# Two cross-attention layers: the first layer's probabilities by stacked products in place of transposes

## The chip, the core and the metric

The kernel runs on one core of a Trainium2 chip. The metric is the device time of one execution in microseconds. It is compared between kernels as the median of several executions.

## The reference, cut to what matters

Two cross-attention layers follow each other on x (8 batches, 512 tokens, 640 channels; 20 heads of 32). The context has 77 rows of 1024 channels for each batch. In layer 0 all 77 rows are text. Everything is float32.

```python
# layer 0 (for each batch and head)
q, k, v = x @ Wq.T, ctx @ Wk.T, ctx @ Wv.T
p = softmax(q @ k.T / sqrt(32))             # 512 x 77
x = (p @ v) @ Wo.T + bo + x
# layer 1: 73 text rows, 4 ip rows
q, k, v = x @ Wq, text @ Wk, text @ Wv
p = softmax(q @ k.T / sqrt(32))             # 512 x 73
sem = l2norm(p @ text) @ l2norm(ip).T       # 512 x 4
p_ip = softmax(q @ (ip @ Wk_ip).T / sqrt(32) + 0.5 * sem) * mask
out = (p @ v + p_ip @ (ip @ Wv_ip)) @ Wo + bo + x
```

## The kernel before, in words

`context_block` runs first (to about 167 us of the span): keys, values and Gram matrices of the context for all batches, written to DRAM. `attention_block` then walks 17 halves n = 0 to 16. Half n holds batch n of layer 0 (n below 8) or batch n-8 of layer 1. A half has ten slots. In slots 0 to 4 TensorE does one query projection each (15 products of 128x512), in slots 5 to 9 one output projection each of the half before (15 products too). Softmax work is laid over the slots by lags: a "unit" i (0 to 9) is half of a head group g = i // 2 (four heads, 128 channels; five groups). The unit's scores (`scores`, six products of 128x308 into `s_ps`) stand in slot i + 1.

float32 accuracy comes from splits into a rounded part and a rest: `x_hl`, `q_hl`, `o_hl`, `key_bd` and the weights have two planes, and a product runs three passes (hi.hi, lo.hi, hi.lo). ScalarE writes the hi plane (`split_x_hi` L963, `q_hl` L997, `evac_o` L1026), and the rest is taken by VectorE, or for x by GpSimd (`split_x_lo` L814).

In layer 0 a unit goes as follows before the change. The scores lie with tokens on the partitions. VectorE takes the row maximum and subtracts it (L1052, L1054), ScalarE takes the exponential (L994), VectorE sums over keys and inverts (L1060, L1072), GpSimd multiplies (`normalise` L822, 128x616). The probabilities must then stand with keys on the partitions for the product with the values: TensorE transposes them, eight 128x96 blocks a unit (`transposes` L1221, into `t_ps`), in slot i + 4, ScalarE copies them to `pT` (L985), and `values_product` (L1256) follows in an even slot.

There is no planner. Each engine has its own program, and the order in it is the order of the calls in its `half` function; `schedule` calls it for the halves, with two hardware loops. An engine takes its instructions strictly in this order, so an instruction that waits for a semaphore holds all behind it. SyncE issues all DMAs of the attention part: `load_keys` (four DMAs a group), `load_x`, `load_res`, `store_out`, `load_values`, in layer 1 `place_ip` (four small DMAs a group that put transposed ip probabilities as rows 96 to 99 into `pT`), and around the change of layers `load_w1`, which brings layer 1's split weights by output column block c, as soon as the last layer 0 projection of that block is done.

## Time and profile before

| | us |
|---|---|
| median of 3 executions (1264.2 to 1268.33) | 1265.66 |
| the profiled execution | 1263.7 |
| its span, first to last instruction | 1261.9 |
| PE busy in the span | 1232.8 |
| DVE, ACT, POOL busy | 750.5, 630.4, 445.9 |

The granted TensorE clock is 0.997 of full speed, so all of the span is at the upper of its two levels. The half n = 0 lies at about 167 to 209 us, the halves 1 to 7 follow at one every 57.5 us, layer 1 from about 612 us on. In the rows, PE is TensorE's products, PEld its weight loads, DVE VectorE, ACT ScalarE, POOL GpSimd, SPq the queue of DMAs that SyncE issues. `a_` ahead of a name is the attention block's tile.

### The profile page before, as it was taken

The numbers are of one execution on the slowest core, as the hardware profiler recorded it, in microseconds if no ns is written. First come the engines' busy times: TensorE is split into PE (matmuls) and PEld (weight loads), VectorE is DVE, ScalarE is ACT, GpSimd is POOL, SyncE is SP. The second block draws the span as 40 slices with busy tenths as digits, with TensorE's granted clock in tenths as the row PEclk, the third lists the DMA queues.
The fourth block names the chain that finished last, engine by engine and source line by source line (L and its number), as shares of the span: only waits on it lengthen the run. The fifth ranks groups of instructions, "written<-read, shape, count | busy, mean of one in ns | idle before, by whom it ended". The sixth has DMA issues, their size and how long they took to land.

```text
span 1261.9 us, 23618 instructions
## 1 busy us (share of the span) xinstructions
PE 1232.8 (98%) x7742; PEld 1029.9 (82%) x7742; DVE 750.5 (59%) x1363; ACT 630.4 (50%) x2013; POOL 445.9 (35%) x391
## 2 busy tenths in 40 slices
...
DMA packets 105354, 123.08 MB, mean 98 GB/s; under 512 B 43579, under 2 KB 69163, under 8 KB 104975
## 3 DMA queue, kind: packets, MB, share of 16 engines
...
q8 instruction: 61, 1.00, 0.3%
...
## 4 chain that ended last, share of the span: by engine, by line
PE 68%; issue 16%; POOL 10%; ACT 2%; DVE 2%; DMA 1%; SPq 1%; POOLq 0%; DVEq 0%; ACTq 0%
PE a_proj_ps L1279 30%; PE a_t_ps L1221 8%; PE a_s_ps L1198 8%; PE ups L495 6%; PE ups L498 6%; POOL a_rnorm L830 5%; PE a_o_ps L1256 5%; POOL x_hl L814 2%; PE a_g_ps L1237 2%; PE a_t_ps L1237 2%; POOL a_e L822 2%; ACT a_e L1012 1%; PE mps L572 1%; PE a_s_ps L1279 1%; POOL a_dot L833 1%
## 5 line engine op out<-in xcount | busy, mean ns | idle before, releaser
L822 POOL TENSOR_TENSOR a_e<-a_e,a_den 128x616 f32<-128x616 f32 (+1 forms) x160 | 191.2, 1195 | 579.3 <-DVE a_den L1072 579.3
L1279 PE MATMUL a_proj_ps<-x_hl,wq_hl 128*128 128x512 f32 x1200 | 304.9, 398 | 1.4 <-PEq L139 1.4
L1279 PE MATMUL a_proj_ps<-a_o_hl,wo_hl 128*128 128x512 f32 x1155 | 293.4, 399 | 1.4 <-DVE a_o_hl L1038 1.4
L1279 PEld LDWEIGHTS a_proj_ps<-x_hl,wq_hl 128*128 128x128 f32 x1200 | 216.8, 188 | 59.3 <-issue 15.1
L1279 PEld LDWEIGHTS a_proj_ps<-a_o_hl,wo_hl 128*128 128x128 f32 x1155 | 209.8, 189 | 55.3 <-issue 14.3
L985 ACT ACTIVATE a_pT<-a_t_ps 96x1024 f32<-96x1024 f32 x160 | 163.4, 1021 | 150.4 <-PE a_t_ps L1221 87.8
L1012 ACT ACTIVATE a_e<-a_s_ps,a_row_max 128x73 f32<-128x73 f32 x640 | 194.2, 337 | 0.0
L1198 PE MATMUL a_s_ps<-a_key_bd,a_q_hl 128*128 128x308 f32 x960 | 174.3, 317 | 4.5 <-issue 2.1
L1221 PEld LDWEIGHTS a_t_ps<-a_ident,a_e 128*96 128x96 f32 x1280 | 141.7, 126 | 41.0 <-issue 30.2
L1221 PE MATMUL a_t_ps<-a_ident,a_e 128*96 128x128 f32 x1280 | 167.4, 274 | 2.1 <-ACT a_pT L985 2.1
L1198 PEld LDWEIGHTS a_s_ps<-a_key_bd,a_q_hl 128*128 128x128 f32 x960 | 139.4, 189 | 13.7 <-issue 8.7
L1012 ACT ACTIVATION_READ_ACCUMULATOR a_e<-a_s_ps,a_row_max 128x1 f32 x640 | 142.8, 223 | 0.0
L830 POOL TENSOR_TENSOR a_rnorm<-a_norm,a_neg_half 128x16 f32<-128x16 f32 x40 | 116.4, 2911 | 56.8 <-DVE a_norm L1095 56.2
L994 ACT ACTIVATE a_e<-a_e 128x616 f32<-128x616 f32 x80 | 57.5, 719 | 131.1 <-DVE a_e L1054 131.1
L1052 DVE TENSOR_REDUCE a_row_max<-a_s_ps 128x8 f32<-128x616 f32 x80 | 63.8, 798 | 79.3 <-PE a_s_ps L1198 79.2
L814 POOL TENSOR_TENSOR x_hl<-a_xraw,x_hl 128x512 fp32r<-128x512 f32 x75 | 96.3, 1284 | 0.0
L1256 PE MATMUL a_o_ps<-a_pT,a_val 96*32 96x512 f32 (+1 forms) x640 | 85.2, 604 | 8.4 <-issue 4.7
L1237 PEld LDWEIGHTS a_t_ps<-a_gm,a_pT 96*128 96x128 f32 x640 | 83.7, 191 | 9.1 <-ACT a_pT L985 2.7
L1237 PEld LDWEIGHTS a_g_ps<-a_gm,a_pT 96*128 96x128 f32 x640 | 83.1, 191 | 6.0 <-DVE a_prod L1084 0.2
L1060 DVE TENSOR_REDUCE a_den<-a_e 128x8 f32<-128x616 f32 x80 | 63.6, 795 | 40.1 <-ACT a_e L994 40.1
L1084 DVE TENSOR_TENSOR a_prod<-a_t_ps,a_e 128x308 f32<-128x308 f32 x80 | 38.3, 479 | 80.8 <-PE a_t_ps L1237 80.6
L1038 DVE TENSOR_TENSOR a_o_hl<-a_o_ps,a_o_hl 128x512 fp32r<-128x512 f32 x80 | 54.9, 686 | 51.9 <-ACT a_o_hl L1026 51.9
...
## 6 DMA issues: line engine op xcount, KB each, us to landing
...
a_key_bd<-keys SPq DMA_DIRECT2D x320, 19.2 KB, 2.2
```

The source lines that it names most:

```text
L495: return nc.tensor.matmul(bank[:, 0:HALF], w[:, a, k, m * P - c0:(m + 1) * P - c0], chl[:, b, k, h * HALF:(h + 1) * HALF], **flags)
L498: return nc.tensor.matmul(bank[0:n, 0:VC], chl[:, b, k, u[1] * P:u[1] * P + n], w[:, a, k, 0:VC], **flags)
L814: nc.gpsimd.tensor_tensor(x_hl[:, 1, k, :], xraw[(par * KC + k) % 2][:], x_hl[:, 0, k, :].bitcast(F32), ALU.subtract).then_inc(x_lo, 1)
L822: nc.gpsimd.tensor_tensor(v, v, r.unsqueeze(3).to_broadcast([P, 2, HG, keys_of(layer)]), ALU.mult).then_inc(prob_done, 1)
L830: nc.gpsimd.tensor_tensor(rnorm[:], norm2[:], neg_half[:], ALU.pow).then_inc(rnorm_done, 1)
L985: nc.scalar.activation(buf[0:WIN, 2 * hp:2 * hp + 2, :], t_ps[0:WIN], ACT.Copy).then_inc(t_copied, 1)
L1012: ex = nc.scalar.activation(e_v[g][:, 2 * tp + b, h, 0:L_TEXT], s_ps[:, b, h * L:h * L + L_TEXT], ACT.Exp, bias=row_max[:, k:k + 1], accum ...
L1198: mm = nc.tensor.matmul(s_ps[:, b, 0:GL], q_hl[:, a, g, t * P:(t + 1) * P], key_bd[:, w, g, :], start=(a == w == 0), stop=(a == 1))
L1221: mm = nc.tensor.transpose(t_ps[0:WIN, hh, t * P:(t + 1) * P], e[:, g, at:at + WIN], ident[:])
L1237: mm = nc.tensor.matmul(g_bank[hh][:, t, :], buf[0:WIN, 2 * hp + hh, t * P:(t + 1) * P], gm[0:WIN, mp, :], start=(t == 0), stop=(t == NT - ...
L1256: mm = nc.tensor.matmul(o_ps[h * D:(h + 1) * D, :], val[0:rows, at:at + D], buf[0:rows, h, :], start=True, stop=True, tile_position=(0, h ...
L1279: mm = nc.tensor.matmul(bank, w[:, a, k, c * P:(c + 1) * P], rhs[:, b, k, :], start=(k == 0 and a == b == 0), stop=(k == k_of - 1 and a == 1))
```

## The change

**First layer by stacked products.** The probabilities of layer 0 are no more transposed. They are computed a second time with keys on the partitions: `log_probs` multiplies a stack of 98 rows `k_st` (for one head: 32 rows of keys hi, 32 hi, 32 lo, two rows of ones) by `q_st` (32 rows of queries hi, 32 lo, 32 hi, and two "log rows" with minus the logarithm of the token's softmax sum, minus its maximum, as hi and lo). One product of 77x512 for a head gives the log of the probability (the three passes stand below each other in the contraction), two a unit, and ScalarE's copy to `pT` becomes an exponential (bias 2.0 as the code has it). `normalise` and the inverse go in layer 0. New in layer 0:

- the scale of the scores is put into layer 0's keys in `context_block`;
- the first pass stays (scores, maximum, difference, exponential, `key_sums`), since the sums are needed; `row_max` and `den` are kept for a whole group and two groups alternate;
- `log_guess`, `log_step` on ScalarE and `negative_lse` on GpSimd: the logarithm of the sums by a first guess from the bits and two corrections by the exponential (three ScalarE and seven GpSimd instructions of 128x16 a group, waiting for each other);
- `transpose_lse` on VectorE (128x512), then `place_lse` on SyncE: four small DMAs a group put the two log rows into `q_st`;
- `stack_from_pool`: eight DMAs a group issued by GpSimd (32x512 each) bring q hi and q lo into `q_st`, behind a one-element gate instruction that carries the waits; `stack_again` on SyncE, one DMA of 32x2048, for the second hi copy; `load_key_stack` on SyncE, six DMAs a batch;
- lags: layer 0's transposes stood in slot i + 4, the stacked products stand in slot i + 5; the values' product moves one slot later, to odd slots; the log of group g stands in slot 2g + 3 and its stack in slot 2g + 2 (`lse_unit`, `stack_unit`).

`q_st` holds two groups, so the stack of group g waits until the products of group g - 2 are done. `q_st` and `k_st` lie over the space of `e14`, the probabilities' tiles of groups 1 to 4, that layer 1 alone uses now.

**SyncE's first half.** Half n = 0 is no more made by the general `half` but by `opening_slot`: keys of three groups, the key stack's first part, two x tiles, and then by slot.

**Second layer's weights by inner block.** `load_w1` loads by contracted block k (all columns), so each load waits until all projections of layer 0's last batch are done, and the first layer 1 projection waits for all five.

The core of the diff:

```diff
-    PV_LAG = (6, 8)
+    T_LAG = (5, 4)
+    PV_LAG = (7, 8)
+    STACK = 3 * D + 2
+    KS_PARTS = ((0, 3), (3, G))
...
-        def load_w1(sp, i, c):
-            sp.wait_ge((qp_ready, op_ready)[i], G * (B - 1) + c + 1)
-            cols = slice(c * P, (c + 1) * P)
-            sp.dma_start((wq_hl, wo_hl)[i][:, :, :, cols].bitcast(F32), split_weights[i][:, :, :, cols]).then_inc(w1_in[c], 16)
+        def load_w1(sp, i, k):
+            sp.wait_ge((qp_ready, op_ready)[i], G * B)
+            sp.dma_start((wq_hl, wo_hl)[i][:, :, k].bitcast(F32), split_weights[i][:, :, k]).then_inc(w1_in[k], 16)
...
+        def load_key_stack(sp, m, part):
+            g0, g1 = KS_PARTS[part]
+            for r, hl in enumerate((0, 0, 1)):
+                src = keys[0].rearrange("g (h d) e b l -> d (g h) e b l", d=D)[:, HG * g0:HG * g1, hl, m]
+                dst = k_st[r * D:(r + 1) * D, g0:g1].rearrange("p g (h l) -> p (g h) l", l=L)
+                sp.dma_start(dst.bitcast(F32), src).then_inc(ks_in[part], 16)
+        def place_lse(sp, m, par, g, layer):
+            sp.wait_ge(lseT_done, G * m + g + 1)
+            rows = q_st[3 * D:STACK, (par * G + g) % 2].rearrange("p h (t q r) -> p (h t) q r", t=NT, r=BLK)
+            for q in range(P // BLK):
+                sp.dma_start(rows[:, :, q, :].bitcast(F32), pipT[q * BLK:q * BLK + 2]).then_inc(lse_in, 16)
...
+        def negative_lse(pool, m, par, g, layer):
+            ...
+            for step in range(2):
+                pool.wait_ge(log_exp, 3 * q + 2 + step)
+                tt(log_e, log_e, den[:, b], ALU.mult).then_inc(lse_step, 1)
+                pool.wait_ge(lse_step, 6 * q + 2 * step + 1)
+                tt(log_n, log_n, log_e, ALU.subtract).then_inc(lse_step, 1)
+            pool.wait_ge(lse_step, 6 * q + 4)
+            if not first(m, g):
+                pool.wait_ge(lseT_done, q)
+            tt(hi, by_head(row_max[:, b]), by_head(log_n), ALU.add).then_inc(lse_step, 1)
+            tt(log_e, row_max[:, b], log_n, ALU.add).then_inc(lse_step, 1)
+            pool.wait_ge(lse_step, 6 * q + 6)
+            tt(lo, by_head(log_e), hi.bitcast(F32), ALU.subtract).then_inc(lse_done, 1)
+        def stack_again(sp, m, par, g, layer):
+            ring = (par * G + g) % 2
+            sp.wait_ge(qs_hi[ring], stack_count(m, par, g))
+            sp.dma_start(q_st[2 * D:3 * D, ring].bitcast(F32), q_st[0:D, ring].bitcast(F32)).then_inc(qs_again[ring], 16)
+        def stack_from_pool(pool, m, par, g, layer):
+            pool.wait_ge(q_lo, G * m + g + 1)
+            if not (isinstance(m, int) and m == 0 and g < 2):
+                pool.wait_ge(t_ready, 10 * m + 2 * g - 2)
+            ...
+            nc.gpsimd.tensor_tensor(gate, gate, gate, ALU.mult).then_inc(gate_done, 1)
+            ring = (par * G + g) % 2
+            for r, landed in enumerate((qs_hi, qs_lo)):
+                for h in range(HG):
+                    pool.dma_start(q_st[r * D:(r + 1) * D, ring, h].bitcast(F32),
+                                   q_hl[h * D:(h + 1) * D, r, g].bitcast(F32)).then_inc(landed[ring], 16)
...
@@ gpsimd
-                    if u := s_unit(*a):
+                    if u := lse_unit(*a, lag=3):
+                        negative_lse(pool, *u)
+                    if u := stack_unit(*a):
+                        stack_from_pool(pool, *u)
+                    if (u := s_unit(*a)) and u[3] == 1:
                         normalise(pool, *u)
...
@@ scalar
+                    if u := lse_unit(*a, lag=3):
+                        log_guess(m, mp, g)
...
+                    if u := lse_unit(*a, lag=3):
+                        log_step(u[0], u[2])
...
+                        rows, what = ((L, ACT.Exp), (WIN, ACT.Copy))[layer]
+                        nc.scalar.activation(buf[0:rows, 2 * hp:2 * hp + 2, :], t_ps[0:rows], what,
...
@@ vector
+            def transpose_lse(m, mp, g, layer):
+                q = G * m + g
+                dve.wait_ge(lse_done, q + 1)
+                if not first(m, g):
+                    dve.wait_ge(lse_in, 16 * (P // BLK) * q)
+                nc.vector.transpose(pipT[:], lse_blocks).then_inc(lseT_done, 1)
...
@@ tensor
+            def log_probs(m, mp, i, layer):
+                if hp == 0:
+                    pe.wait_ge(qs_lo[ring], stack_count(m, mp, g))
+                    pe.wait_ge(qs_again[ring], again_count(m, mp, g))
+                    pe.wait_ge(lse_in, 16 * (P // BLK) * (G * m + g + 1))
...
+                for hh in range(2):
+                    h = 2 * hp + hh
+                    mm = nc.tensor.matmul(t_ps[0:L, hh, :], k_st[0:STACK, g, h * L:(h + 1) * L], q_st[0:STACK, ring, h, :],
+                                          start=True, stop=True)
...
-                if isinstance(n, int) and n == B:
-                    pe.wait_ge(w1_in[slot], 16)
+                if isinstance(n, int) and n == B and slot == 0:
+                    for k in range(KC):
+                        pe.wait_ge(w1_in[k], 16)
```

How the engines' orders move is shown at three places, all in an inner half of layer 0. GpSimd first, before: one slot of 5 to 9 and the start of the next (L822 is `normalise`, L814 is `split_x_lo`).

```order
L819 REGISTER_ALU
L822 TENSOR_TENSOR a_e<-a_e,a_den 128x616 [waits a_rden_done]
L813 REGISTER_ALU
L814 TENSOR_TENSOR x_hl<-a_xraw,x_hl 128x512 [waits a_x_hi]
L819 REGISTER_ALU
```

Now, slot 8 and the beginning of slot 9 (L908 is the gate, L912 the stack's DMAs, L865 `split_x_lo`, L884 and L886 the corrections of `negative_lse`):

```order
L905 REGISTER_ALU [waits a_q_lo]
L908 TENSOR_TENSOR a_pip<-a_pip 128x1 [waits a_gate_done,a_t_ready]
L912 DMA a_q_st<-a_q_hl 32x512 x8
L865 TENSOR_TENSOR x_hl<-a_xraw,x_hl 128x512 [waits a_x_hi]
L883 ISA
L884 TENSOR_TENSOR a_logit<-a_logit,a_den 128x16 [waits a_log_exp]
L885 ISA
L886 TENSOR_TENSOR a_logit<-a_logit 128x16 [waits a_lse_step]
L883 REGISTER_ALU
L884 TENSOR_TENSOR a_logit<-a_logit,a_den 128x16 [waits a_log_exp]
L885 REGISTER_ALU
L886 TENSOR_TENSOR a_logit<-a_logit 128x16 [waits a_lse_step]
```

Two large instructions a slot (one in slots 0 to 4) have become eight DMA issues every second slot and a chain of seven small ones, which three further rows (L891, L892, L894) complete, with the x rest (L865) in between.

TensorE, the same place. Before, two slots of 5 to 9 (L1256 values' product, L1221 transposes, L1198 scores, L1279 output projection):

```order
L1256 MATMUL a_o_ps<-a_pT,a_val 32x512 [waits a_o_lo,a_t_copied]
L1256 MATMUL a_o_ps<-a_pT,a_val 32x512 x3
L1221 MATMUL a_t_ps<-a_ident,a_e 96x128 [waits a_t_copied,a_prob_done]
L1221 MATMUL a_t_ps<-a_ident,a_e 96x128 x7
L1198 MATMUL a_s_ps<-a_key_bd,a_q_hl 128x308 [waits a_sub_done,a_q_lo]
L1198 MATMUL a_s_ps<-a_key_bd,a_q_hl 128x308 x5
L1279 MATMUL a_proj_ps<-a_o_hl,wo_hl 128x512 [waits a_y_out,a_o_lo]
L1279 MATMUL a_proj_ps<-a_o_hl,wo_hl 128x512 x14
```

Now (L1459 values' product, L1423 the stacked products, L1382 scores, L1483 projection):

```order
L1459 MATMUL a_o_ps<-a_pT,a_val 32x512 [waits a_o_lo,a_t_copied]
L1459 MATMUL a_o_ps<-a_pT,a_val 32x512 x3
L1423 MATMUL a_t_ps<-a_q_st,a_k_st 77x512 [waits a_lse_in,a_t_copied,a_qs_again1,a_qs_lo1]
L1423 MATMUL a_t_ps<-a_q_st,a_k_st 77x512
L1382 MATMUL a_s_ps<-a_key_bd,a_q_hl 128x308 [waits a_sub_done,a_key_in4,a_q_lo]
L1382 MATMUL a_s_ps<-a_key_bd,a_q_hl 128x308 x5
L1483 MATMUL a_proj_ps<-a_o_hl,wo_hl 128x512 [waits a_y_out,a_o_lo]
L1483 MATMUL a_proj_ps<-a_o_hl,wo_hl 128x512 x14
```

Eight transposes have become two products, and their wait is now for DMAs (`lse_in`, `qs_again`, `qs_lo`) in place of `prob_done`.

ScalarE, an odd slot of 5 to 9. Before (L1026 `evac_o`, L985 the copy to `pT`, L994 the exponential, L963 `split_x_hi`):

```order
L1026 ACTIVATE a_o_hl<-a_o_ps 128x512 [waits a_pv_ready]
L985 ACTIVATE a_pT<-a_t_ps 96x1024 [waits a_t_ready]
L993 REGISTER_ALU
L994 ACTIVATE a_e<-a_e 128x616 [waits a_sub_done]
L963 ACTIVATE x_hl<-a_xraw 128x512 [waits a_x_in0]
```

Now (L1158 and L1161 `log_guess`, L1197 `evac_o`, L1166 `log_step`, L1133 the exponential to `pT`, L1143 the first exponential, L1105 `split_x_hi`):

```order
L1158 ACTIVATE a_logit<-a_den,a_mask_log 128x16 [waits a_den_done,a_lse_done]
L1160 ISA
L1161 ACTIVATE a_logit<-a_logit 128x16 [waits a_log_exp]
L1197 ACTIVATE a_o_hl<-a_o_ps 128x512 [waits a_pv_ready]
L1165 ISA
L1166 ACTIVATE a_logit<-a_logit 128x16 [waits a_lse_step]
L1133 ACTIVATE a_pT<-a_t_ps,a_mask_log 77x1024 [waits a_t_ready]
L1142 REGISTER_ALU
L1143 ACTIVATE a_e<-a_e 128x616 [waits a_sub_done]
L1101 REGISTER_ALU
L1105 ACTIVATE x_hl<-a_xraw 128x512 [waits a_x_in1]
```

`log_step` waits for GpSimd's first correction, and all that stands below it waits with it.

## Rows read from the trace of the kernel before

**Rows 1.** The page: busy time, share of the span and instructions of each engine
```profile
PE 1232.8 (98%) x7742; PEld 1029.9 (82%) x7742; DVE 750.5 (59%) x1363; ACT 630.4 (50%) x2013; POOL 445.9 (35%) x391
```

**Rows 2.** Windows, half 2: stretch, length, PE, PEld, DVE, ACT, POOL busy, PEclk, DMA
```profile
255.90:313.30 57.40, 57.38 (x331) 45.06 (x330) 35.95 (x55) 25.94 (x36) 18.40 (x15) 1.00 0.26 80
```

**Rows 3.** Chain of waits: start, us, what (two halves apart)
```profile
255.87 3.45 PE a_proj_ps L1279 x15
...
370.78 3.45 PE a_proj_ps L1279 x15
```

**Rows 4.** Timeline of PE, two slots: start, us, line, operands
```profile
305.14 1.03 PE L1221 MATMUL a_t_ps<-a_ident,a_e 128*96 128x128 f32 x8
305.93 1.10 PE L1198 MATMUL a_s_ps<-a_key_bd,a_q_hl 128*128 128x308 f32 x6
306.87 3.60 PE L1279 MATMUL a_proj_ps<-a_o_hl,wo_hl 128*128 128x512 f32 x15
310.40 1.06 PE L1256 MATMUL a_o_ps<-a_pT,a_val 96*32 96x512 f32 x8
311.40 1.08 PE L1221 MATMUL a_t_ps<-a_ident,a_e 128*96 128x128 f32 x8
312.23 1.09 PE L1198 MATMUL a_s_ps<-a_key_bd,a_q_hl 128*128 128x308 f32 x6
```

**Rows 5.** Source line of GpSimd's DMA issues: min/median/max ns, first and last start
```profile
L235 POOL DMA_DIRECT2D raw<-L_WvT x2: 887/910/932, 15.8 to 40.5; - x2
...
L235 POOL DMA_DIRECT2D raw<-L_WkT x1: 1096/1096/1096, 14.7 to 14.7; - x1
...
L235 POOL DMA_DIRECT2D raw<-xT x1: 865/865/865, 119.2 to 119.2; - x1
```

**Rows 6.** Groups by line and form: busy, mean ns; idle before, releaser
```profile
L822 POOL TENSOR_TENSOR a_e<-a_e,a_den 128x616 f32<-128x616 f32 x80 | 97.3, 1217 | 299.7 <-DVE a_den L1072 299.7
L814 POOL TENSOR_TENSOR x_hl<-a_xraw,x_hl 128x512 fp32r<-128x512 f32 x75 | 96.3, 1284 | 0.0
L985 ACT ACTIVATE a_pT<-a_t_ps 96x1024 f32<-96x1024 f32 x160 | 163.4, 1021 | 150.4 <-PE a_t_ps L1221 87.8 <-PE a_o_ps L1256 62.6
L994 ACT ACTIVATE a_e<-a_e 128x616 f32<-128x616 f32 x80 | 57.5, 719 | 131.1 <-DVE a_e L1054 131.1
L1005 ACT ACTIVATE a_att<-a_s_ps 128x32 f32<-128x32 f32 x80 | 15.6, 195 | 43.6 <-DVE a_row_max L1050 43.5
L1125 DVE STREAM_TRANSPOSE a_pipT<-a_pip 128x512 f32<-128x512 f32 x40 | 28.5, 711 | 4.2
L963 ACT ACTIVATE x_hl<-a_xraw 128x512 fp32r<-128x512 f32 x75 | 48.0, 641 | 0.0
```

**Rows 7.** Timeline of GpSimd in layer 1: dependent instructions
```profile
804.67 0.30 POOL L833 TENSOR_TENSOR a_dot<-a_dot,a_rnorm 128x64 f32<-128x64 f32 x1
805.19 0.32 POOL L839 TENSOR_TENSOR a_logit<-a_att,a_dot 128x64 f32<-128x64 f32 x1 [0.23 <-POOL a_dot L833]
```

**Rows 8.** SyncE's queue, timeline: issues in layer 0 and at place_ip
```profile
309.87 2.85 SPq L777 DMA_DIRECT2D a_key_bd<-keys  x4
...
658.25 2.80 SPq L799 DMA_DIRECT2D a_pT<-a_pipT  x4
```

**Rows 9.** DMA issues: KB each, median us to landing
```profile
a_key_bd<-keys SPq DMA_DIRECT2D x320, 19.2 KB, 2.2
...
wo_hl<-split_weights SPq DMA_DIRECT2D x5, 640.0 KB, 5.4
```

**Rows 10.** Chain of waits: a landing of place_ip's DMA
```profile
660.41 4.08 DMA a_pT<-a_pipT
```

**Rows 11.** Timeline of PE at the opening, half 0 into half 1
```profile
177.87 3.61 PE L1279 MATMUL a_proj_ps<-x_hl,wq_hl 128*128 128x512 f32 x15
...
209.55 3.85 PE L1279 MATMUL a_proj_ps<-x_hl,wq_hl 128*128 128x512 f32 x15
213.24 1.04 PE L1221 MATMUL a_t_ps<-a_ident,a_e 128*96 128x128 f32 x8
```

269 lines of the change are left out of this document (193 added, 76 removed).

## The prediction, made before the changed kernel was run

> **What bounds the kernel now.** First the page's busy times [rows 1]: TensorE is busy 98% of the span, GpSimd 35%. Then the windows [rows 2]: half 2 of layer 0 has 57.38 us of TensorE in 57.40, VectorE 36, ScalarE 26, GpSimd 18.4. The chain of waits agrees: the same projection comes round in 370.78 - 255.87 = 114.91 us for two halves, 57.45 each [rows 3], and nothing but TensorE lies between. So in halves 1 to 7 a microsecond of TensorE saved is a microsecond won, as long as no other engine then needs more than TensorE for the same slots. GpSimd's idle time in layer 0 is what the change spends. A half is ten slots, so a pair of slots (one head group) takes 57.45 / 5 = 11.49 us.
>
> **TensorE.** The transposes of a unit take 305.93 - 305.14 = 0.79 us in one slot and 312.23 - 311.40 = 0.83 in the other, start to start [rows 4], mean 0.81. Two products of 512 columns replace them. Fifteen such products of the projections take 310.40 - 306.87 = 3.53 us with what follows, or 3.45 alone [rows 3], 0.23 each, so 0.46 a unit. That they use 98 rows by 77 columns instead of 128 by 128 is shown by no row; I take the same 0.23. Bounds: 0.16, as the scores' 0.94 for six products of 308 columns [rows 4], and 0.27, the values' product's 1.00 for four of 512 columns in the same group. A unit saves 0.35, a pair 0.70, a half 3.5. TensorE alone would need 10.79 a pair and 53.95 a half.
>
> **GpSimd, per pair.** `normalise` goes (2 x 1.22 [rows 6]). In come:
> - Eight issues of DMAs. Eleven issues by GpSimd stand in the trace; they hold the engine 0.85 to 0.93 us, the first 1.10 [rows 5]. All have 128 partitions and 640 or 1024 runs; the new ones have 32 partitions and 32 runs of 2 KB. The nearest row is xT with runs of 2 KB: 0.865. I take this, 6.9 us a pair. The cheap end is what SyncE needs for a DMA with one run a partition, 0.6 to 0.7 (2.85 / 4 and 2.80 / 4 [rows 8]); below that no row of such small pieces leads. The dear end is 1.10.
> - The gate, one element: 0.2.
> - `negative_lse`, seven instructions of 128x16. From 616 elements (1217 ns [rows 6]) to 64 (0.30 us [rows 7]) one element costs 1.66 ns, so 16 cost 0.22, seven 1.5. Four hand-overs on the same engine at up to 0.23 [rows 7], I take 0.15: 0.6. One trip to ScalarE and back: an exponential below the 0.195 of 128x32 [rows 6] and two hand-overs of 0.15: 0.5. Sum 2.6; bounds 1.9 and 3.3.
> - In slots 5 to 9 two x rests of 1.28 [rows 6], as before. In an odd slot the rest follows `negative_lse` and waits for `split_x_hi`, which on ScalarE stands behind `log_step`, the exponential to `pT` (1.02) and the first exponential (0.72) and takes 0.64 [rows 6]: 2.4 us after `log_step`, while GpSimd needs 1.7 for its last five instructions. Wait 0.6.
>
> Slots 0 to 4: 6.9 + 0.2 + 2.6 = 9.7 a pair, below TensorE's 10.79. Slots 5 to 9: 9.7 + 2.56 + 0.6 = 12.9 a pair, above it by 2.1, and there are 2.5 pairs. GpSimd can't work ahead: the stack of group g waits for the products of group g - 2, and what is behind it in GpSimd's order is the logarithm, for which `log_step` holds ScalarE (and with it the copy of `t_ps` that TensorE's next products need) and `transpose_lse` holds VectorE. So GpSimd's excess becomes TensorE's wait. The slack between is small: stack 7.1, log 2.6, transpose 0.7 [rows 6] and a hand-over 0.1, four DMAs on SyncE 2.8 [rows 8], landing 2.2 as `a_key_bd` [rows 9], then TensorE's products, scores, projection and next products 5.3: 20.8 us, against 2 x 10.79 = 21.6 for the two pairs that the two buffers allow. I take 0.5 us a half of slack. A half: 53.95 + 2.5 x 2.1 - 0.5 = 58.7 us, 1.3 more than before. Seven halves: +9.
>
> **The Trainium skill on these issues.** In rows 5 an issue holds GpSimd 0.87 us. "DMA: Bandwidth & Descriptors" (section "Latency and other measured facts") gives about 1 us to the first byte for a DMA issued by GpSimd, for the descriptors that its software writes, and about 0.6 for SyncE's. As an estimate by that page an issue is 1.0 us and the sum below is some 22 us higher; by the rows it is not.
>
> **The opening.** Half 0 has no output projections, so TensorE leaves it early: the projection of half 1's slot 0 runs from 209.55 to 213.24 [rows 11]. GpSimd is the bound there. The third projection ends at 177.87 + 3.45 = 181.3; `q_hl` and `log_guess` follow on ScalarE, so the first log starts at about 182.6. Then GpSimd's list: log 185.2, stack 192.3, log 194.9, x 196.2, stack 203.3, x 204.6, log 207.2, x 208.5, stack 215.6, x 216.9, log 219.5, x 220.8. The last three products of half 1's first projection wait for that last x rest, and end at 221.5 instead of 213.2: +8.3. SyncE's written-out first half only keeps its own loads out of the way of this.
>
> **The rest.** Half 8 still has five layer 0 units in its slots 0 to 4: -1.8. VectorE gets 0.7 a pair and loses two inverses, ScalarE gets three small ones; at 36 and 26 us of 58 both are covered, but for the ordered waits above. SyncE in a half: 20 key DMAs of 0.71, 20 of 0.70 for the log rows, about 26 others of 0.3 to 0.7: some 40 us of 58. If its cover goes, each log row lands later. The weights by inner block: five loads of 5.4 us [rows 9] at worst, the last issued in slot 8 of half 7, two slots (11 us) ahead of the first layer 1 projection; the other five have five slots. Cost 0; 5.4 if slot 8's issue is late. Layer 1 is otherwise as before.
>
> **Sum.** 9 + 8.3 - 1.8 = +15.5 on the profiled execution's 1263.7 gives 1279. The median of the runs is 2.0 above the profiled one, so I predict 1280. With d us for an issue, 8 d a pair, 2.5 pairs and seven halves and three stacks in the opening make 164 us per us of d: the change breaks even at d = 0.77. One us more in `negative_lse` is worth 20 us.
>
> **Rivals.**
> 1. *The issues are cheap, TensorE stays the bound (faster).* 32 runs against 640 could take less, and both large forms (640 and 1024 runs) differ by only 0.04, so the run count hardly shows; that speaks for a fixed part of about 0.8 and against this rival. At 0.6 to 0.74 the formula gives -28 to -5; TensorE's own floor is 7 x 3.5 + 1.8 = -26. So 1238 to 1259; at 0.68 it is 1249.
> 2. *Balance.* d = 0.80 or a log chain of 1.9 us leave +1 to +4 or so: 1262 to 1268.
> 3. *The log rows' way binds.* If the landing takes 4.1 us, as it once did next to other traffic [rows 10], the loop is 22.7 us for two pairs, 11.35 each, so slots 0 to 4 lose 0.56 a pair too and the slack goes: 2.5 x 0.56 + 0.5 = 1.9 a half, +13, 1293.
> 4. *The issues are dear.* At 1.10 [rows 5] slots 5 to 9 cost 14.8 a pair and slots 0 to 4 cost 11.6: +38 and +14 more, 1330. Only the first issue of the program was so long. That page's 1 us would be 1302 and belongs here.
>
> That the products don't replace the transposes can't be: the order has two for eight.
>
> **How the numbers follow.** The forecast (issues of 0.82 to 0.94, 1269 to 1292) has 0.38, rival 1 0.34, rival 2 0.12, rival 3 0.09, rival 4 0.07. This kernel's measurement tells about 0.3%, 4 us, from no change: faster is rival 1 with a little of its near side lost, 0.34; the same 0.12; slower 0.54. The range cuts the lowest part of rival 1 and rival 4 with the upper half of rival 3: 1243 to 1297. The forecast's own range is 1269 to 1292.
>
> **What would show it.** The group of GpSimd's DMA issues with 320 of them, near 0.87 us each; the idle time ahead of the stacked products, put down to the log rows' DMA or to `t_copied` and above 3 us a half; GpSimd over 90% busy in slots 5 to 9 and nearly without idle time in half 0; the projection of half 1's slot 0 ending near 221; two stacked products at 0.46 start to start. If GpSimd's issues are below 0.77 us, or if they hold the engine less than the record says, the sign is wrong. If the halves are 54 us long with issues of 0.87, the step on order (GpSimd's excess becomes TensorE's wait) has failed. If layer 1's halves change, I have missed something.

## The result, and the profile after

The changed kernel takes 1252.85 us (median of six runs, 1249.56 to 1256.26) against 1263.93 (1263.49 to 1268.33) for the kernel before, measured beside it: ratio 0.9905, 95% interval 0.9886 to 0.9924. It is about 1% faster. The prediction said 1280 us and, as the likeliest, slower.

The page of the kernel after, section 1 (busy time, share of the span, instructions), then the granted clock in 40 slices, and its most telling group of section 5 (busy, mean ns of one, idle before it):

```profile
PE 1212.0 (97%) x7262; PEld 995.7 (80%) x7262; DVE 764.0 (61%) x1324; ACT 659.0 (53%) x2133; POOL 576.8 (46%) x954
...
PEclk9999996999999999999999999999999999999988
...
L912 POOL DMA_DIRECT2D a_q_st<-a_q_hl x320 | 159.1, 504 | 8.3 <-issue 8.1
```

Against [rows 1], TensorE is busy 20.8 us less with 480 instructions fewer, and GpSimd 131 us more. The 320 new issues are there, but at a mean of 0.504 us, not 0.865. The timeline of GpSimd shows them and the log chain around them (start, us; "x8" is eight in a row), in the opening:

```profile
184.87 3.98 POOL L912 DMA_DIRECT2D a_q_st<-a_q_hl  x8
190.95 0.22 POOL L884 TENSOR_TENSOR a_logit<-a_logit,a_den 128x16 f32<-128x16 f32 x1 [2.10 <-ACT a_logit L1161]
...
192.90 0.23 POOL L894 TENSOR_TENSOR a_pip<-a_logit,a_pip 128x16 fp32r<-128x16 f32 x1
194.16 1.26 POOL L865 TENSOR_TENSOR x_hl<-a_xraw,x_hl 128x512 fp32r<-128x512 f32 x1 [1.04 <-ACT x_hl L1105]
195.39 0.19 POOL L908 TENSOR_TENSOR a_pip<-a_pip 128x1 f32<-128x1 f32 x1
```

Eight issues take 3.98 us, 0.498 each. The log chain takes 193.13 - 190.95 = 2.18 us, the x rest 1.26 behind a wait of 1.04, the gate 0.19.

The chain of waits, the same projection two halves apart, and the window of one half (columns as in [rows 2]):

```profile
261.59 3.42 PE a_proj_ps L1483 x15
...
314.77 3.42 PE a_proj_ps L1483 x15
...
367.94 3.42 PE a_proj_ps L1483 x15
```

```profile
267.48:320.66 53.18, 53.18 (x272) 40.04 (x271) 36.93 (x50) 29.30 (x50) 34.05 (x85) 1.00 0.68 171
```

A half is 53.18 us where it was 57.45 [rows 3]. TensorE has no idle time in it; GpSimd is busy 34 us instead of 18.4, and the DMA engines' share went from 0.26 to 0.68 [rows 2]. The timeline of TensorE (start, us) answers to [rows 4]:

```profile
318.12 1.06 PE L1459 MATMUL a_o_ps<-a_pT,a_val 77*32 77x512 f32 x8
319.12 0.69 PE L1423 MATMUL a_t_ps<-a_q_st,a_k_st 98*77 98x512 f32 x2
319.64 1.01 PE L1382 MATMUL a_s_ps<-a_key_bd,a_q_hl 128*128 128x308 f32 x6
320.49 3.56 PE L1483 MATMUL a_proj_ps<-a_o_hl,wo_hl 128*128 128x512 f32 x15
323.89 0.63 PE L1423 MATMUL a_t_ps<-a_q_st,a_k_st 98*77 98x512 f32 x2
324.36 1.01 PE L1382 MATMUL a_s_ps<-a_key_bd,a_q_hl 128*128 128x308 f32 x6
```

Start to start, the two stacked products take 0.52 and 0.47 us where the transposes took 0.83 and 0.79. The scores behind them take 0.85 (319.64 to 320.49) where they took 0.94, which the prediction did not have.

Where the 11.6 us between the two profiled spans (1261.9 and 1250.3) come from, by the starts of the first projection of a half:

| stretch | before | after | difference |
|---|---|---|---|
| to the start of half 2 | 267.15 | 272.04 | +4.9 |
| halves 2 to 7 | 344.44 | 323.53 | -20.9 |
| half 8 | 69.25 | 70.86 | +1.6 |
| half 9 to the end | 581.06 | 583.87 | +2.8 |

Six times 4.28 is 25.7, so halves 2 to 7 lost nearly 5 of what they won; 4.5 of it is in half 7, which takes 57.66 us. The loss is at its end (timeline of TensorE, in brackets the idle time and what ended it):

```profile
586.99 0.66 PE L1423 MATMUL a_t_ps<-a_q_st,a_k_st 98*77 98x512 f32 x2 [1.93 <-DMA a_q_st<-a_pipT]
587.48 1.52 PE L1382 MATMUL a_s_ps<-a_key_bd,a_q_hl 128*128 128x308 f32 x6
588.80 4.72 PE L1483 MATMUL a_proj_ps<-a_o_hl,wo_hl 128*128 128x512 f32 x15
...
594.65 1.09 PE L1382 MATMUL a_s_ps<-a_key_bd,a_q_hl 128*128 128x308 f32 x6 [0.66 <-DVE a_e L1229]
595.57 3.61 PE L1483 MATMUL a_proj_ps<-x_hl,wq_hl 128*128 128x512 f32 x15
```

A log row lands late, TensorE idles 1.93 us, and the scores and the projection behind it are slow: 1.52 and 4.72 us, where they take 1.01 and 3.56 above. The window of these 20 us shows the granted clock, and so does one of the opening (stretch, length, PE ... PEclk, DMA share, GB/s):

```profile
200.00:215.00 15.00, 9.75 (x33) 6.14 (x33) 8.75 (x12) 8.38 (x15) 10.56 (x27) 0.50 0.54 124
...
580.00:600.00 20.00, 17.41 (x82) 12.47 (x80) 10.42 (x15) 8.01 (x14) 11.40 (x26) 0.91 0.85 262
```

Between 200 and 215 us TensorE works 9.75 of 15 us and its granted clock is at the lower level (0.50, 1.2 GHz); six scores take 1.74 us there and the projection at 215.91 takes 5.07. It came down between 192 and 200 us (0.90 from 192 to 196, 0.50 from 196 to 200), where TensorE had waits of 1.62, 0.83 and 1.29 us. "TensorE: Matmul & The Clock Gate" of the Trainium skill (section on the HAM clock gate) has the clock set by how busy the engine has lately been; these rows agree. The same two windows of the kernel before have the clock at 1.00, with TensorE busy 13.06 and 20.00 us:

```profile
200.00:215.00 15.00, 13.06 (x85) 9.51 (x86) 11.46 (x19) 9.40 (x14) 10.73 (x9) 1.00 0.37 97
580.00:600.00 20.00, 20.00 (x120) 15.70 (x120) 11.35 (x18) 9.08 (x13) 8.17 (x8) 1.00 0.45 125
```

### The profile page after: what moved, and what is told of

It is laid out like the page before. It is cut to its first block, busy times and chain, and to the rows that moved or that the text cites. A ratio compares the mean times of both kernels' runs of the same rounds, so it can differ in the third digit from the quotient of the medians.

```text
span 1250.3 us, 24072 instructions
## 1 busy us (share of the span) xinstructions
PE 1212.0 (97%) x7262; PEld 995.7 (80%) x7262; DVE 764.0 (61%) x1324; ACT 659.0 (53%) x2133; POOL 576.8 (46%) x954
## 4 chain that ended last, share of the span: by engine, by line
PE 59%; issue 24%; POOL 8%; ACT 2%; DMA 2%; SPq 2%; DVE 2%; POOLq 0%; DVEq 0%; ACTq 0%
PE a_proj_ps L1483 26%; PE a_s_ps L1382 7%; PE ups L501 6%; PE ups L498 6%; PE a_o_ps L1459 4%; PE a_t_ps L1423 3%; POOL x_hl L865 3%; PE a_t_ps L1404 2%; POOL a_e L873 2%; PE a_g_ps L1440 2%; PE a_t_ps L1440 2%; ACT a_e L1183 2%; POOL a_rnorm L921 1%; SPq L802 1%; SPq L817 1%
## 5 line engine op out<-in xcount | busy, mean ns | idle before, releaser
L1483 PE MATMUL a_proj_ps<-x_hl,wq_hl 128*128 128x512 f32 x1200 | 305.1, 399 | 1.4 <-PEq L142 1.4
L1483 PE MATMUL a_proj_ps<-a_o_hl,wo_hl 128*128 128x512 f32 x1155 | 295.1, 401 | 1.4 <-DVE a_o_hl L1210 1.4
L1483 PEld LDWEIGHTS a_proj_ps<-x_hl,wq_hl 128*128 128x128 f32 x1200 | 219.0, 189 | 60.6 <-issue 15.1
L1483 PEld LDWEIGHTS a_proj_ps<-a_o_hl,wo_hl 128*128 128x128 f32 x1155 | 211.2, 190 | 56.3 <-issue 15.1
L873 POOL TENSOR_TENSOR a_e<-a_e,a_den 128x584 f32<-128x584 f32 x80 | 94.1, 1176 | 284.8 <-DVE a_den L1243 284.8
L1382 PE MATMUL a_s_ps<-a_key_bd,a_q_hl 128*128 128x308 f32 x960 | 172.0, 315 | 6.9 <-issue 2.4
L1382 PEld LDWEIGHTS a_s_ps<-a_key_bd,a_q_hl 128*128 128x128 f32 x960 | 148.8, 193 | 24.8 <-issue 9.4
L912 POOL DMA_DIRECT2D a_q_st<-a_q_hl x320 | 159.1, 504 | 8.3 <-issue 8.1
L1133 ACT ACTIVATE a_pT<-a_t_ps 96x1024 f32<-96x1024 f32 x80 | 81.8, 1022 | 110.9 <-PE a_o_ps L1459 64.5
L1183 ACT ACTIVATION_READ_ACCUMULATOR a_e<-a_s_ps,a_row_max 128x1 f32 x640 | 140.2, 219 | 0.0
L1223 DVE TENSOR_REDUCE a_row_max<-a_s_ps 128x8 f32<-128x616 f32 (+1 forms) x160 | 124.4, 777 | 22.9 <-PE a_s_ps L1382 20.2
L865 POOL TENSOR_TENSOR x_hl<-a_xraw,x_hl 128x512 fp32r<-128x512 f32 x75 | 96.7, 1289 | 52.1 <-ACT x_hl L1105 52.0
L1143 ACT ACTIVATE a_e<-a_e 128x616 f32<-128x616 f32 x80 | 57.5, 719 | 106.9 <-DVE a_e L1229 106.1
L1133 ACT ACTIVATE a_pT<-a_t_ps,a_mask_log 77x1024 f32<-77x1024 f32 x80 | 88.2, 1103 | 20.1 <-PE a_t_ps L1423 20.0
L1459 PE MATMUL a_o_ps<-a_pT,a_val 77*32 77x512 f32 (+1 forms) x640 | 87.8, 621 | 4.6 <-issue 3.7
L1235 DVE TENSOR_REDUCE a_den<-a_e 128x8 f32<-128x616 f32 x80 | 63.1, 789 | 36.6 <-ACT a_e L1143 36.6
```

Of the source, the lines that this page charges most:

```text
L865: nc.gpsimd.tensor_tensor(x_hl[:, 1, k, :], xraw[(par * KC + k) % 2][:], x_hl[:, 0, k, :].bitcast(F32), ALU.subtract).then_inc(x_lo, 1)
L873: nc.gpsimd.tensor_tensor(v, v, r.unsqueeze(3).to_broadcast([P, 2, HG, keys_of(layer)]), ALU.mult).then_inc(prob_done, 1)
L912: pool.dma_start(q_st[r * D:(r + 1) * D, ring, h].bitcast(F32), q_hl[h * D:(h + 1) * D, r, g].bitcast(F32)).then_inc(landed[ring], 16)
L1133: nc.scalar.activation(buf[0:rows, 2 * hp:2 * hp + 2, :], t_ps[0:rows], what, bias=log_c[0:rows, 1:2] if layer == 0 else 0.0).then_inc(t_c ...
L1183: ex = nc.scalar.activation(e_v[g][:, 2 * tp + b, h, 0:L_TEXT], s_ps[:, b, h * L:h * L + L_TEXT], ACT.Exp, bias=row_max[:, 0, k:k + 1], ac ...
L1223: nc.vector.tensor_reduce(mx, src, AX.X, ALU.max, negate=True).then_inc(max_done, 1)
```

## The experiments

All ratios are to the kernel before, run beside them. The kernel after has its ratio from the result above and wasn't run beside these, so two changed kernels are compared by their ratios; the intervals are about 0.2% each way, and a difference between two of them under some 3 us is not shown. "Half 8 starts" is the start of its first projection, 595.57 in the kernel after.

### What an issue of GpSimd costs

The added code (shortened; `w` is the weights' tile `wq_hl` in SBUF, and behind every second issue GpSimd waits for both to land):

```
+for rows, k, n in ((32, 1, 512), (P, 1, 512), (32, 5, 512),
+                   (P, 5, 512), (P, 5, 640), (32, 1, 128)):
+    for rep in range(4):
+        pool.dma_start(shape_sink[0:rows, rep % 2, 0:k, 0:n],
+                       w[0:rows, rep % 2, 0:k, 0:n])   # ...
```

> The kernel before with 24 timed DMA issues of GpSimd added ahead of its loop (four each of 32 rows x 512, 128 x 512, 32 x (5x512), 128 x (5x512), 128 x (5x640), 32 x 128 float32), from the weights in SBUF to a scratch tensor in HBM; what the scratch holds is used by nothing. The question is why the new issues took 0.498 us and the old ones of 640-element runs 0.865. Theory: the issue is priced by the descriptors it writes, so 32x512 takes about 0.50, 128x512 between 0.55 and 0.9, and the 128x(5x512) shape 0.865 or more. Rival: the price goes by the queue or by the direction (a store to HBM against a copy inside SBUF), so that all six shapes lie within 0.05 us of each other, near 0.87. Second rival: it goes by bytes; then 32x128 is well under 32x512.

The timeline of GpSimd, two issues a row, in the order of the list:

```profile
168.34 1.09 POOL L942 DMA_DIRECT2D shape_sink<-wq_hl  x2 [0.20 <-issue]
...
173.98 1.11 POOL L942 DMA_DIRECT2D shape_sink<-wq_hl  x2 [1.82 <-DMA shape_sink<-wq_hl]
...
182.65 1.21 POOL L942 DMA_DIRECT2D shape_sink<-wq_hl  x2 [2.51 <-DMA shape_sink<-wq_hl]
...
193.85 1.77 POOL L942 DMA_DIRECT2D shape_sink<-wq_hl  x2 [4.53 <-DMA shape_sink<-wq_hl]
...
212.34 1.11 POOL L942 DMA_DIRECT2D shape_sink<-wq_hl  x2 [7.48 <-DMA shape_sink<-wq_hl]
...
231.82 1.05 POOL L942 DMA_DIRECT2D shape_sink<-wq_hl  x2 [8.66 <-DMA shape_sink<-wq_hl]
```

| shape | contiguous runs | us for two issues (both pairs) |
|---|---|---|
| 32 x 512 | 32 | 1.09, 0.99 |
| 128 x 512 | 128 | 1.11, 1.07 |
| 32 x (5 x 512) | 160 | 1.21, 1.15 |
| 128 x (5 x 512) | 640 | 1.77, 1.75 |
| 128 x (5 x 640), whole rows | 128 | 1.11, 1.06 |
| 32 x 128 | 32 | 1.05, 0.99 |

The theory holds and both rivals fall. The price rises with the contiguous runs: 0.50 to 0.55 us at 32, 0.53 to 0.56 at 128, 0.58 to 0.61 at 160 and 0.88 at 640, where the kernel before had 0.865. Between 32 and 640 that is about 0.6 ns a run on top of 0.48 us. The line doesn't go on: with 1024 runs the kernel before took 0.88 to 0.93 [rows 5], where it would give 1.1. That flat end is what the prediction read its fixed part from. It does not go with bytes: 1.6 MB in 128 long runs costs what 256 KB in 128 runs costs, and 64 KB costs what 16 KB does. Nor by the direction: 32 x 512 to HBM costs what the change's copies inside SBUF cost. "Perfetto Trace Analysis" of the Trainium skill (section "DMA Instruction — SWDGE (GPSIMD)") has the recorded interval of such an issue end when the last descriptor is written; a duration that rises with the runs agrees.

### The issue made dear again, in three doses

The kernel after, with small in-place products of GpSimd put ahead of each of the stack's eight DMAs; here one each (shortened):

```
 for h in range(HG):
+    more_gate()       # waits for the one before it, then gate *= gate
     pool.dma_start(q_st[r * D:(r + 1) * D, ring, h], ...)
```

> The kernel after, with one more small GpSimd product (128x16, in place, on zeros; about 0.22 us) ahead of each of the eight DMAs of a stack: an issue then costs GpSimd about 0.72 us. The sum of the prediction with the measured prices has GpSimd at about 4.0 + 0.2 + 2.2 + 2.6 + 1.0 = 9.9 us per pair of slots in slots 5 to 9, and now 11.7, against TensorE's 10.65. Theory (the step of the prediction on GpSimd's length was right in form, and only the price of an issue was wrong): a half of layer 0 grows from 53.2 to about 55.8, the whole to about 1270. Rival (the five slots' spare time takes it up, or the log rows have slack): half 53.2, whole 1252 to 1255.

> As the kernel with one extra product per DMA, with two (an issue then costs about 0.94 us, a little over the 0.865 that the prediction used). Theory: GpSimd's pair is 13.5 us in slots 5 to 9 against TensorE's 10.65, so the half grows by 2.5 x 2.85 = 7.1 to about 60.3, and the whole to about 1302; the price of an issue alone then turned the sign of the prediction. Rival: GpSimd's time beside TensorE is not what binds; half under 55, whole under 1265.

> The kernel after, with 14 of the small GpSimd products spread over the eight DMAs of a stack (two ahead of six of them, one ahead of the other two). By the two dose runs before it, the first product beside an issue added 0.165 us and the second 0.285, so an issue costs GpSimd (3.98 + 1.32 + 1.71)/8 = 0.876 us: the 0.865 on which the prediction stood. Theory (only the price of the issue was wrong): a half of layer 0 takes about the 58.7 us of the prediction's sum and the whole about 1280; by the line through the run with two products (0.953 us, 60.3 to 60.9 a half, slope 20 us per us) a half is 58.8 and the whole 1300. Rival: the step has slack of its own (the run with one product at 0.665 us lost nothing where that sum gives +1.8 a half), so that a half stays under 55 and the whole under 1265.

| kernel | issue to issue | GpSimd's pair, slots 5 to 9 | a half, of halves 2 to 6 | whole, ratio (95%) |
|---|---|---|---|---|
| after | 0.498 | not full | 53.17 | 1252.85, 0.9905 |
| one product | 0.665 | 11.1 to 11.4 | 53.18 to 55.73, mean 54.07 | 1258.76, 0.9956 (0.9939 to 0.9972) |
| 14 products | about 0.877 | 12.92 | 58.3 to 63.1 | 1296.47, 1.0254 (1.0239 to 1.0269) |
| two products | 0.953 | 13.52 | 60.8 to 64.6 | 1314.75, 1.0392 (1.0370 to 1.0414) |

The 0.877 is the mean of six issues at 0.947 and two at 0.665. The run with 14 products is the world of the prediction. GpSimd's timeline there (the first of two slots has the x rest and the gates of one stack, the next round begins one pair on), then TensorE, and the window of a half:

```profile
312.69 1.30 POOL L865 TENSOR_TENSOR x_hl<-a_xraw,x_hl 128x512 fp32r<-128x512 f32 x1 [0.80 <-ACT x_hl L1113]
313.95 0.74 POOL L911 TENSOR_TENSOR a_pip<-a_pip 128x1 f32<-128x1 f32 x3
...
325.61 1.30 POOL L865 TENSOR_TENSOR x_hl<-a_xraw,x_hl 128x512 fp32r<-128x512 f32 x1 [0.80 <-ACT x_hl L1113]
326.87 0.73 POOL L911 TENSOR_TENSOR a_pip<-a_pip 128x1 f32<-128x1 f32 x3
```

```profile
337.38 0.69 PE L1431 MATMUL a_t_ps<-a_q_st,a_k_st 98*77 98x512 f32 x2 [2.08 <-ACT a_pT L1141]
...
338.76 3.56 PE L1491 MATMUL a_proj_ps<-x_hl,wq_hl 128*128 128x512 f32 x15
```

```profile
292.25:350.62 58.37, 53.84 (x272) 39.80 (x271) 36.35 (x51) 28.46 (x51) 47.30 (x156) 1.00 0.62 158
```

A pair is 326.87 - 313.95 = 12.92 us for GpSimd, and the half is 58.37 us with 4.5 of them idle on TensorE, which waits for ScalarE's copy of `t_ps` (1.61 and 2.08 us at 324.45 and 337.38). The prediction had 12.9 and 58.7. So its steps on GpSimd's length and on its order behind the stack hold once the issue costs what they assumed, and the price of the issue alone turns 0.99 into 1.025.

With one product GpSimd needs 0.5 to 0.7 us a pair more than TensorE's 10.63, and the formula gives a half of 53.8 to 54.5. Half 2 shows none of it, but the halves 3, 4 and 5 take 55.73, 54.66 and 53.60 us, and the mean of halves 2 to 6 is 54.07. The window of half 2 (from its slot 3 on), and TensorE in halves 3 and 4:

```profile
288.19:341.36 53.17, 53.17 (x271) 40.02 (x271) 37.03 (x50) 29.10 (x51) 40.96 (x125) 1.00 0.69 173
```

```profile
355.90 0.69 PE L1431 MATMUL a_t_ps<-a_q_st,a_k_st 98*77 98x512 f32 x2 [0.46 <-ACT a_pT L1141]
379.01 0.68 PE L1431 MATMUL a_t_ps<-a_q_st,a_k_st 98*77 98x512 f32 x2 [1.17 <-ACT a_pT L1141]
391.15 0.69 PE L1431 MATMUL a_t_ps<-a_q_st,a_k_st 98*77 98x512 f32 x2 [1.24 <-ACT a_pT L1141]
```

These are waits for the same copy of `t_ps` as in the run with 14 products, so the formula holds at the small dose too, on average. A single half can hide the excess (in slots 0 to 4 GpSimd has less to do than TensorE and catches up: at 334.80, in those of half 3, it waits 1.42 us for TensorE); why it comes out in half 3 and not in half 2 wasn't measured. Of this run's 6 us over the kernel after, half 7 starts 3.9 us later and half 8 5.1 (its first projection waits 0.80 us for `wq_hl` and takes 5.15).

The run with 14 products is at 1296, not 1280. Half 2 starts 13.2 us later than before, where the prediction's sum has 8.3 + 1.3 = 9.6. And in the stretches between 350 and 526 us, where TensorE waits often, the granted clock is 0.91 to 0.97 and single projections take 5.0 to 5.4 us; its halves 2 to 7 take 361.0 us and not 6 x 58.37 = 350.2.

### The opening: clock, SyncE's order, GpSimd's issues

> The kernel after, with products of TensorE added in slots 5 to 9 of the first half (8, 8, 5, 8 and 8 of 128 x 128 x 384, into a bank that nothing reads then), so that TensorE is not idle while it waits for the log rows and transposes of the opening. Theory: the opening's loss (half 2 starts 4.7 us later than before) is mostly the granted clock, which stood at 0.50 between 200 and 215 us; kept busy, it stays near 1.0, the projection of slot 0 of half 1 takes 3.7 instead of 5.07, and the whole falls by 2 to 4 us against the kernel after, to about 1249. Rival: the loss is the chain of waits itself (gaps of 0.8 to 2.5 us for log rows and DMAs); then the clock rises and half 1 starts no earlier, and the whole stays within 1 us of 1252 or is longer by what the added products delay.

The products were added in slots 5 to 9 of half 0 (shortened):

```
+for k in range({5: 8, 6: 8, 7: 5, 8: 8, 9: 8}.get(slot, 0)):
+    nc.tensor.matmul(g_ps, wq_hl[:, 0, k % KC, 0:P], wq_hl[:, 0, k % KC, 0:NT * WIN])
```

1253.65 us, 0.9915 (0.9899 to 0.9932), the same as the kernel after. The window from 200 to 215 us has the clock at 0.71 instead of 0.50, and the first projection of half 1 takes 4.00 instead of 5.07, but it starts at 218.25, 2.3 us later, and half 2 at 275.1. The rival holds: the clock rises and half 1 starts no earlier, and with work to fill its gaps TensorE still waits 2.72 us at 215.77 for the copy of `t_ps`. The added products also take time ahead of the scores (1.56 to 2.77 us in the slots of this window), so what the clock alone is worth there isn't separated.

> The kernel after, with SyncE's first half issued in the general order again (all keys, stacks, values and constants up front, then the loop's slots). Theory: in the general order the keys, values and constants stand ahead of the first log row's transfers and of half 1's inputs, so TensorE's waits for log rows in the opening grow by 1 to 4 us and the whole goes to 1253 to 1257. Rival: the opening is bound by GpSimd and ScalarE's chain of log rows, not by what SyncE issues first; then half 1 starts within 1 us of 215.9 and the whole is within 1 us of 1252.5.

SyncE's written-out first half taken out, and the general code back in its place (all 20 `load_keys` DMAs and the constants first). 1258.96 us, 0.9953 (0.9939 to 0.9966): 6 us slower than the kernel after, more than the theory's 1 to 4. The timeline of SyncE's queue:

```profile
169.43 13.53 SPq L802 DMA_DIRECT2D a_key_bd<-keys  x20
...
188.64 0.44 SPq L769 DMA_DIRECT2D a_xraw<-xT  x1
189.12 2.50 SPq L802 DMA_DIRECT2D a_key_bd<-keys  x4
191.66 0.59 SPq L899 DMA_DIRECT2D a_q_st<-a_q_st  x1
```

and what TensorE then waits for:

```profile
196.63 1.11 PE L1393 MATMUL a_t_ps<-a_q_st,a_k_st 98*77 98x512 f32 x2 [5.79 <-DMA a_q_st<-a_q_st]
```

The first copy of a stack is issued at 191.66, behind the 26 DMAs of keys, the values, the constants, an input and the first keys of half 1; the kernel after issues it at 179.94. TensorE waits 5.79 us for it. The kernel after has the same two products 7.0 us earlier and without a wait:

```profile
189.63 0.66 PE L1423 MATMUL a_t_ps<-a_q_st,a_k_st 98*77 98x512 f32 x2
```

Half 2 starts at 278.85, 6.8 us later; from there to half 7 the halves are the same 53.17.

> The kernel after, with the lo half of the first four stacks of half 0 (four DMAs each) issued by SyncE ahead of its copy of the stack, in place of GpSimd. GpSimd's rounds in the opening (log to log 10.9 and 9.8 us: 190.95, 200.75, 211.61) fall by 4 x 0.498 = 2.0 us each. Theory (the opening is bound by the number of issues of GpSimd): two to three rounds lie ahead of half 1, so the projection of half 1's slot 0 starts 4 to 6 us earlier than 215.9, near 211, half 2's slot 0 near 268, and the whole is 1247 to 1249. Rival: SyncE's log rows then come later by its four issues of 0.6 to 0.7 us, which stand ahead of them, and the landing binds; then half 1 starts within 1.5 us of 215.9 and the whole stays at 1252 or is up to 4 us longer.

```
 for r, landed in enumerate((qs_hi, qs_lo)):
+    if r == 1 and isinstance(m, int) and m == 0 and g < 4:
+        continue      # SyncE issues these four, ahead of stack_again
```

1258.56 us, 0.9949 (0.9937 to 0.9961), slower than the kernel after; half 1 starts at 219.01 and half 2 at 274.88. The theory falls. GpSimd does get shorter (four issues in 2.00 us), but it then idles: before its x rests it waits 4.30 and 2.71 us for ScalarE's half of the split. SyncE's four issues take 2.45 us a round ahead of the copy of the stack, and TensorE waits 3.23 us for log rows at 201.75 where it waited 1.29. So GpSimd's issues alone aren't the bound of the opening. As I read these waits, the log rows, the copy of `t_ps` and the x splits form one loop through SyncE, TensorE, ScalarE and GpSimd, in which work moved from one of them to another stays; no run here shows the loop by itself. Only 2.8 of this run's 6 us are in the opening. Another 4.0 are in half 4 of the profiled run (57.19 us), where a log row is late far from any load of weights:

```profile
398.86 0.69 PE L1438 MATMUL a_t_ps<-a_q_st,a_k_st 98*77 98x512 f32 x2 [2.40 <-DMA a_q_st<-a_pipT]
```

### The second layer's weights

> The kernel before, with only its weight loads of the second layer by inner block. What the prediction priced at 0. Theory: 0 within 1.5 us of the kernel before. Rival: half 8's first projection, which then waits for all five blocks, is late, and the whole is 2 to 5 us slower.

1265.83 us, 1.0016 (1.0006 to 1.0026). Priced at 0 in the prediction, it costs about 2 us in the old kernel (0.8 to 3.3 by the interval). Half 8 starts 0.8 us later (612.43 against 611.59) and half 9 0.8 earlier, so the traces don't place it, and all of the difference between these two profiled runs is behind 680 us; I leave it open.

> The kernel after, with the second layer's weights loaded by column block, one block in each of slots 3 to 7 of half 7 and from slot 6 of half 8, and waited for block by block, as in the kernel before. Theory: the load of the weights by inner block falls in slots 5 to 8 of half 7, beside the log rows, at a DMA share of 0.85; the row lands late there (1.9 us of wait) and the clock then falls to 0.91. Spread over more slots, that wait goes, half 8 starts about 2 to 5 us earlier and the whole is 1248 to 1251. Rival: by column block a load has runs of 512 bytes in place of 2560 and so takes the DMA engines longer; it then meets the log rows all the same and half 8 starts within 1 us of 595.6, the whole at 1252 to 1256.

1256.41 us, 0.9944 (0.9931 to 0.9957): by column block, as before, the kernel after would be some 4 us slower. The wait moves and grows: 3.13 us for a log row at 578.61, half 8 starts at 598.17. The whole is the rival's, 0.4 us above its range; half 8 is 2.6 us later than in the kernel after, where the rival had within 1. The rival's reason, shorter runs, wasn't separated from the blocks' other slots.

The timing of the blocks by inner block was then changed in both directions, and the loads taken out:

```
-for k in {5: [0], 6: [1, 2], 7: [3], 8: [4]}.get(slot, []):
+for k in {5: [0, 1], 6: [2, 3, 4]}.get(slot, []):              # early
+for k in {6: [0], 7: [1, 2], 8: [3], 9: [4]}.get(slot, []):    # late
```

> The kernel after, with the second layer's wq blocks issued two in slot 5 and three in slot 6 of half 7 (one in 5, two in 6, one in 7, one in 8 in the kernel after). The late log row there was issued from 578.2 and TensorE waited 1.93 us for it, with a block of 640 KB in flight from 572.1 and 573. Theory (the bytes of the blocks delay the row that is issued right behind them): the wait moves one slot pair forward and does not go, 1 to 4 us between slots 6 and 8; whole 1251 to 1255. Rival: the total of late loads decides and an earlier end frees slot 8; then 1248 to 1250.

> The kernel after, with the same blocks one in slot 6, two in slot 7, one in slot 8 and one in slot 9. Theory: the rows of slots 6 and 7 land in time, but the last block is issued at about 589 and needs 5 to 9 us, so half 8's first projection (595.6), which waits for all five, starts 1 to 3 us late; whole 1252 to 1256. Rival: the last block lands in time and the wait for the log row goes, 1249 to 1251.

> The kernel after without any load of the second layer's weights and without the waits for them; the second layer then computes with the first layer's weights, so its output is not the reference's. It gives the floor of the transition. Theory: the waits for log rows at the end of half 7 (1.93 us) and the fall of the clock behind them (0.91) come from the weight loads; without them half 8's slot 0 starts 53.17 us behind half 7's 537.9 + 0, at 591.1 in place of 595.6, and the whole is 4 to 5 us shorter, 1247 to 1249. Rival: they come from the stores and inputs that half 7 has anyway; then half 8 starts at 594 or later and the whole is within 1.5 us of 1252.

| kernel | half 7's start | half 8's start | whole, ratio (95%) |
|---|---|---|---|
| after | 537.91 | 595.57 | 1252.85, 0.9905 |
| early | 540.57 | 603.02 | 1255.87, 0.9928 (0.9911 to 0.9946) |
| late | 540.28 | 606.13 | 1262.09, 0.9976 (0.9963 to 0.9990) |
| no weights | 536.96 | 590.13 | 1246.13, 0.9864 (0.9840 to 0.9888) |

TensorE's timeline of the early kernel:

```profile
594.25 1.11 PE L1423 MATMUL a_t_ps<-a_q_st,a_k_st 98*77 98x512 f32 x2 [6.53 <-DMA a_q_st<-a_pipT]
```

and of the late one:

```profile
606.13 6.30 PE L1483 MATMUL a_proj_ps<-x_hl,wq_hl 128*128 128x512 f32 x15 [6.80 <-DMA wq_hl<-split_weights]
```

and of the one without weights:

```profile
588.81 0.63 PE L1422 MATMUL a_t_ps<-a_q_st,a_k_st 98*77 98x512 f32 x2
589.28 1.01 PE L1381 MATMUL a_s_ps<-a_key_bd,a_q_hl 128*128 128x308 f32 x6
590.13 2.20 PE L1479 MATMUL a_proj_ps<-x_hl,wq_hl 128*128 128x512 f32 x9
```

Without the loads half 7 takes 590.13 - 536.96 = 53.17 us, to the hundredth what the halves before it take, and there is no wait; with them 57.66. Half 8 starts at 590.13, a little before the theory's 591.1. So the 4.5 us that half 7 lost are the weights' DMAs: log rows of 4 KB are issued behind blocks of 640 KB. Issued earlier, the blocks make one row 6.53 us late; issued later, the last block itself is 6.80 us late for the projection, more than the theory's 1 to 3, behind another wait of 4.71 us (for VectorE, at 597.46). By the two ratios the loads cost 5 us of the whole, by the medians 6.7. The early kernel's profiled run has a span of 1260.4 us against a median of 1255.87, so its wait may be longer there than it mostly is. Of the four placements run, the change's own is better than by column block and than late; early (0.9928, 0.9911 to 0.9946) isn't told from it (0.9905, 0.9886 to 0.9924).

## Why the prediction was wrong, by its own steps

- **The price of an issue, the step that failed.** It took 0.865 us from the xT row [rows 5] for issues of 32 runs; they took 0.498. The text had the difference in shape in it (640 and 1024 runs against 32) and set it aside, because those two rows differ by only 0.04 us. From two points at the far end it concluded on a fixed part of 0.8; the fixed part is below 0.5 (0.48 by the line from 32 to 640 runs). It also gave SyncE's 0.6 to 0.7 us as a floor, and the true price lay below the floor. By the slope of its own formula, 164 us per us, 0.367 us too much is 60 us, cut off by TensorE's bound at -26. Rival 1 had this case with the right mechanism, chance 0.34 and 1238 to 1259. At 0.498 its sum stands at TensorE's bound, 1240; that 1252.85 lies 13 us above and still inside is in part luck, as the losses that fill the gap (opening, weights, half 8) aren't in it.
- **The rule cited.** "DMA: Bandwidth & Descriptors" of the Trainium skill (section "Latency and other measured facts") has about 1 us to the first byte. That is a latency of the transfer, not the time that GpSimd is held. The trace shows both apart: an issue holds the engine 0.498 us, and the median landing of these DMAs is 3.5 us. So it prices another thing than this term, and the 1302 worked out from it fell with rival 4.
- **TensorE's gain** had the right sign and was too small: -3.5 a half by the sum, -4.28 measured. The stacked products took 0.495 us a unit, not 0.46; but the scores behind them fell from 0.94 to 0.85. Ten units at 0.315 + 0.085 make 4.0 of the 4.28.
- **The rest of GpSimd's list** held: log chain 2.18 us (predicted 2.6, bounds 1.9 and 3.3), each small product 0.22, gate 0.19. The wait for the x split was sized 0.6 and is 0.80 where GpSimd is the bound (14 products) and 1.03 to 1.09 in the opening.
- **GpSimd's excess becomes TensorE's wait** was right in form: 12.92 us a pair and 58.37 a half in the run at 0.877 us. At 0.665 it held as well, with a mean half of 54.07 where the form gives 53.8 to 54.5, though half 2 alone hides it. The break-even of 0.77 us lies between the two runs that enclose it, 1258.8 at 0.665 and 1296.5 at 0.877; a straight line between them meets 1264 at 0.69.
- **The opening** was priced +8.3 at the end of half 1's first projection, forecast near 221. It ended at 220.91 against 213.24, +7.7. That is luck: the list that gave 221.5 has three stacks of dear issues, and at 0.498 they are 8.8 us shorter, so it would have given about 213, no loss. What stood there instead were waits for log rows and for the copy of `t_ps` (1.15 and 2.52 us, at 208.26 and 213.44) and a granted clock of 0.50; GpSimd's last x rest was done at 216.1. The rest of half 1 won 2.8 back, so half 2 starts +4.9. "SyncE's written-out first half only keeps its own loads out of the way" named the effect and put no number to it: that order is worth 6 us, and without it the change would give half its gain.
- **The weights at 0** was wrong in size: their transfers make the log rows of half 7 late, 4.5 us in that half and 5 to 6.7 in the whole (ratios 0.9905 and 0.9864, medians 1252.85 and 1246.13). The prediction looked at whether the weights come in time and not at who comes late behind them, though its rival 3 was about the log row's landing.
- **Half 8** was to give -1.8 and took +1.6. To its first output projection it needs 33.55 us where it needed 30.50: TensorE waits 0.84, 0.36 and 1.40 us for ScalarE, which has both layers' exponentials there, against 0.25 before, and by the longer lag one values' product more (1.00) stands in it, three for two. Behind that it is 1.4 us shorter, as a wait of 1.5 us for `place_ip`'s row is gone. The +2.8 of layer 1 isn't explained. In the profiled runs of the eleven experiments on the loop (all but the issue shapes) the same stretch, half 9 to the end, lies between 582.1 and 586.4 us, and two runs that share the old kernel's attention code there, but for the weights' loads, gave 581.1 and 586.4, so it may be no more than the spread of single runs; the granted clock of the last 82 us is 0.91 against 0.96.
